# Fetching 128 single rows per round on one queue from byte offsets, and sharing layer-1 weight loads between two chunks of an expert

### What does this kernel compute?

```python
# x: (6250, 256), src, dst: 200000 edges, dst sorted; E = 64 experts, D = 256, H = 512, top 2
h = x * rsqrt(deg_out)[:, None]
m = segment_sum(h[src], dst, 6250) * rsqrt(deg_in)[:, None]     # gather 200000 rows, add by destination
y = m @ W_gc + b_gc + x @ W_res + b_res
vals, idx = top_k(y @ Wg + bg, 2); gates = softmax(vals)
# each expert e, on the tokens that chose it (12500 places over 64 experts):
h1 = gelu(xe @ w1[e] + b1[e]);  h2 = h1 @ w2[e] + b2[e]
y = y + sum(gates * h2)
y = batch_norm(y) * gamma + beta
out = layer_norm(x + y)
```

### What does the change do?

ScalarE multiplies a round's 128 node numbers by 1024 into a list of byte offsets (`row_off`). SyncE loads these into registers, 32 at a time, and issues all 128 row DMAs from a flat byte view of the table, with the register as the offset; ScalarE issues none. The copy into the ring is of all 128 rows and stands after group 1 of the round (group 5 in round 0). In the expert part, if an expert has two or more chunks, the first two go through layer 1 as one matmul of 256 columns per weight tile, in two halves of the hidden size, the Gelu takes both chunks at once, and layer 2 starts on the first half of both.

```diff
-        row_list = rng[0:1, :, 0:P].bitcast(I32)
+        row_list = rng[0:1, 0, 0:P].bitcast(I32)
+        row_off = sb("row_off", [1, 2, P], I32)
+        row_bytes = row_buf[:, :, :].bitcast(U8)
+        table_bytes = table.rearrange("n d -> (n d)").bitcast(U8)
...
-            def fetch_rows(it, par):
-                sp.wait_ge(listed, it * 16 + 16)
+            def fetch_rows(it, par, final=False):
+                sp.wait_ge(offsets_ready, it + 1)
                 sp.sem_inc(sp_starts, 1)
-                for b in range(SP_ROWS // BLOCK):
-                    sp.load(row_regs, row_list[0:1, par, b * BLOCK:(b + 1) * BLOCK])
-                    for r in range(BLOCK):
-                        home = row_buf[b * BLOCK + r:b * BLOCK + r + 1, par, :]
-                        sp.dma_start(home, row_of(sp, row_regs[r])).then_inc(sp_rows[b], 16)
-                for b in range(SP_ROWS // BLOCK):
-                    sp.wait_ge(sp_rows[b], it * (16 * BLOCK) + 16 * BLOCK)
+                if not final:
+                    list_rows(it + 1)
+                for b in range(P // BLOCK):
+                    _, offsets = nc.values_load_multi_w_load_instructions(
+                        row_off[0:1, par, b * BLOCK:(b + 1) * BLOCK], engines=[mybir.EngineType.SP], min_val=0,
+                        max_val=(N - 1) * ROW_BYTES, skip_runtime_bounds_check_because="the list of sources holds nodes")
+                    for r, offset in enumerate(offsets):
+                        p = b * BLOCK + r
+                        sp.dma_start(row_bytes[p:p + 1, par, :], table_bytes[bass.ds(offset, ROW_BYTES)].rearrange("(o e) -> o e", o=1)
+                                     ).then_inc(sp_rows, 16)
+                sp.wait_ge(sp_rows, it * (16 * P) + 16 * P)
                 sp.sem_inc(rows_there, 1)
...
-                act.load(row_regs, row_list[0:1, bass.ds(par, 1), r0:r0 + ACT_ROWS])
-                for r in range(ACT_ROWS):
-                    act.dma_start(ring(ROW_Q)[r0 + r:r0 + r + 1, CPG - 1, 0:D], row_of(act, row_regs[r])).then_inc(act_rows, 16)
...
+            def offsets(r, par):
+                act.wait_ge(listed, r * 16 + 16)
+                act.sem_inc(act_starts, 1)
+                act.activation(row_off[0:1, par, :] if isinstance(par, int) else row_off[0:1, bass.ds(par, 1), :], row_list,
+                               ACT.Copy, scale=float(ROW_BYTES)).then_inc(offsets_ready, 1)
+
+            def place_rows(it, par, first):
+                if not first:
+                    act.wait_ge(acc_added, it * RING)
                 act.wait_ge(rows_there, it + 1)
                 act.sem_inc(act_starts, 1)
-                act.activation(ring(ROW_Q)[0:SP_ROWS, CPG - 1, 0:D], row_buf[0:SP_ROWS, bass.ds(par, 1), :],
-                               ACT.Copy).then_inc(rows_placed, 1)
+                act.activation(ring(ROW_Q)[:, CPG - 1, 0:D], row_buf[:, bass.ds(par, 1), :], ACT.Copy).then_inc(rows_placed, 1)
...
-                    if q < ACT_TURNS:
-                        fetch_rows(it, par, q, first)
-                    if q == ACT_TURNS - 1:
-                        place_rows(it, par)
+                    if first and q == 0:
+                        offsets(1, 1)
+                    if q == (ROW_Q - 1 if first else PLACE_Q):
+                        place_rows(it, par, first)
+                        if more:
+                            offsets(it + 2, par)
...
+                with pe.If(nch > 1):
+                    for m in range(HK):
+                        for c in range(DK):
+                            last = pe.matmul(banks[2 + m // 2][:, m % 2 * 2 * P:(m % 2 + 1) * 2 * P], w1s[:, par, c, m * P:(m + 1) * P],
+                                             xgT[:, 0:2, c, :], start=c == 0, stop=c == DK - 1)
+                        if m % 2:
+                            last.then_inc(l1_done[m // 2], 1)
...
+                with act.If(nch > 1):
+                    for half in range(2):
+                        if half:
+                            act.wait_ge(l1_done[1], e + 1)
+                        for j in range(2 * half, 2 * half + 2):
+                            last = act.activation(h1[:, 0:2, j, :], banks[2 + half][:, j % 2 * 2 * P:(j % 2 + 1) * 2 * P], ACT.Gelu,
+                                                  bias=b1e[:, j:j + 1])
+                        last.then_inc(h1_ready[half], 1)
...
+                with pe.If(nch > 1):
+                    for half in range(2):
+                        pe.wait_ge(h1_ready[half], e + 1)
+                        for k in range(2):
+                            for m in range(2 * half, 2 * half + 2):
+                                last = pe.matmul(out_bank(k), h1[:, k, m, :], w2s[:, par, m, :], start=m == 0, stop=m == HK - 1)
+                            if half:
+                                last.then_inc(l2_done[k], 1)
```

More of the change, by code:

```diff
@@ L8 @@
 U32 = mybir.dt.uint32
+U8 = mybir.dt.uint8
 I16 = mybir.dt.int16
@@ L39 @@
 BLOCK = 32
-SP_ROWS = 96
-ACT_ROWS = 8
-ACT_TURNS = (P - SP_ROWS) // ACT_ROWS
+ROW_BYTES = 4 * D
+PLACE_Q = 1
 MAIN = 3
@@ L231, in graph_moe_kernel @@
         code_ready = sem("code_ready")
-        listed, list_read, sp_starts = sem("listed"), sem("list_read"), sem("sp_starts")
-        sp_rows = [sem(f"sp_rows{b}") for b in range(SP_ROWS // BLOCK)]
-        rows_there, rows_placed, act_rows = sem("rows_there"), sem("rows_placed"), sem("act_rows")
+        listed, offsets_ready, sp_starts = sem("listed"), sem("offsets_ready"), sem("sp_starts")
+        sp_rows, rows_there, rows_placed = sem("sp_rows"), sem("rows_there"), sem("rows_placed")
         idx_ready = sem("idx_ready")
@@ L260, in graph_moe_kernel @@
                                                               sem("xtra_scattered"))
-        xtra_all, pool_starts, act_starts = sem("xtra_all"), sem("pool_starts"), sem("act_starts")
+        xtra_all, pool_starts, act_starts, pe_starts = sem("xtra_all"), sem("pool_starts"), sem("act_starts"), sem("pe_starts")
         y2_in = [sem("y2_in0"), sem("y2_in1")]
@@ L286, in ring @@
             return ring_low[:, q, :, :] if q < RING // 2 else ring_high[:, q - RING // 2, :, :]
[L288 to L292, removed]
         def pool_chunks(q, final):
@@ L406, in weights, with list_rows @@
                 sp.dma_start(b2s[:, par, :], b2[bass.ds(e, 1), :].rearrange("o d -> (o d)").partition_broadcast(P)).then_inc(b2_in[par], 16)
-            row_regs = [sp.alloc_register(f"sp_row{r}") for r in range(BLOCK)]
-            def list_rows(it, par):
+            def list_rows(it):
                 at = it * (RING * CPG * P) + (ROW_Q * CPG + CPG - 1) * P
-                sp.dma_start(row_list[0:1, par, :], src[bass.ds(at, P)].rearrange("(o e) -> o e", o=1)).then_inc(listed, 16)
-            def fetch_rows(it, par):
-                sp.wait_ge(listed, it * 16 + 16)
+                sp.dma_start(row_list, src[bass.ds(at, P)].rearrange("(o e) -> o e", o=1)).then_inc(listed, 16)
+            def fetch_rows(it, par, final=False):
+                sp.wait_ge(offsets_ready, it + 1)
                 sp.sem_inc(sp_starts, 1)
-                for b in range(SP_ROWS // BLOCK):
-                    sp.load(row_regs, row_list[0:1, par, b * BLOCK:(b + 1) * BLOCK])
-                    for r in range(BLOCK):
-                        home = row_buf[b * BLOCK + r:b * BLOCK + r + 1, par, :]
-                        sp.dma_start(home, row_of(sp, row_regs[r])).then_inc(sp_rows[b], 16)
-                for b in range(SP_ROWS // BLOCK):
-                    sp.wait_ge(sp_rows[b], it * (16 * BLOCK) + 16 * BLOCK)
+                if not final:
[9 more added lines that the diff above has]
+                sp.wait_ge(sp_rows, it * (16 * P) + 16 * P)
                 sp.sem_inc(rows_there, 1)
@@ L426, in _ @@
             sp.wait_ge(nb_done, 1)
-            list_rows(0, 0)
+            list_rows(0)
             sp.wait_ge(table_first, 16)
@@ L430, in _ @@
             fetch_rows(0, 0)
-            list_rows(1, 1)
             fetch_rows(1, 1)
-            with sp.Fori(1, (STEPS - 1) // 2) as i:
+            with sp.Fori(1, (STEPS - 1) // 2 - 1) as i:
                 for par in range(2):
                     it = i * 2 + par
-                    sp.wait_ge(list_read, it - 1)
-                    list_rows(it, par)
                     sp.wait_ge(rows_placed, it - 1)
+                    sp.sem_inc(sp_starts, 1)
                     fetch_rows(it, par)
+            for par in range(2):
+                sp.wait_ge(rows_placed, STEPS - 4 + par)
+                fetch_rows(STEPS - 3 + par, par, par == 1)
             sp.wait_ge(slots_mm, 1)
@@ L679, in _, with step @@
             act.wait_ge(code_ready, 1)
[L681 to L692, removed]
-                act.load(row_regs, row_list[0:1, bass.ds(par, 1), r0:r0 + ACT_ROWS])
-                for r in range(ACT_ROWS):
```

(72 more changed lines are left out.)

### Where does the old version spend its time?

How to read it: one execution, slowest core, us unless ns; L and a number is a source line. 1 busy time by engine, 2 the same in 40 slices (tenths; PEclk the granted TensorE clock), 3 DMA queues, 4 the chain that set the end, 5 groups by cost and what they waited for, 6 DMA issues and landing times.

```text
span 4243.8 us, 57816 instructions
## 1 busy us (share of the span) xinstructions
PE 2168.3 (51%) x10250; PEld 1781.5 (42%) x10251; DVE 1225.4 (29%) x3115; ACT 439.9 (10%) x1390; POOL 1853.3 (44%) x1938
## 2 busy tenths in 40 slices
PE   8722223332334434544454445555555677887852
PEld 8622222222233323333343334444444567776741
DVE  9801111111112221222232223333333521212147
ACT  2000000000000000000000001001111122222203
POOL 0064444444544444445444444444444165555520
PEclk5566666666666666777677777777777789889986
DMA  6132222222222222222222222222222143444451
GB/s 206 62 95 63 60 60 64 66 66 63 73 67 72 67 65 61 71 67 75 72 64 72 64 71 67 70 71 72 72 73 71 57 136 128 151 148 142 147 178 61
DMA packets 211682, 361.84 MB, mean 85 GB/s; under 512 B 46696, under 2 KB 133558, under 8 KB 211534
## 3 DMA queue, kind: packets, MB, share of 16 engines
q0 software_dynamic: 92112, 226.49, 18.2%
q1 hardware_dynamic: 110266, 126.48, 9.3%
q10 hardware_dynamic: 9156, 7.48, 0.5%
HBM read 327.93 MB, written 57.52 MB: 91 GB/s over the span
## 4 chain that ended last, share of the span: by engine, by line
SPq 38%; issue 32%; PE 12%; another core or an unknown queue 6%; DVE 5%; DMA 3%; DVEq 2%; ACT 1%; PEld 0%; POOL 0%; ACTq 0%; PEldq 0%; POOLq 0%
SPq L420 25%; SPq L290 9%; PE bank L1379 4%; SPq L417 4%; PE bank L1373 4%; PE bank L1238 2%; PE bank L1258 1%; DMA row_buf<-table 1%; DMA rng<-in_src_dram 1%; DMA stage<-y 1%; PE bank L1364 1%; DVE stage L839 1%; ACT ring L737 1%; DVE acc L1156 0%
## 5 line engine op out<-in xcount | busy, mean ns | idle before, releaser
L516 POOL DMA_INDIRECT stage<-table,ring_idx x739 | 698.7, 945 | 1019.3 <-ACT ring_idx L638 726.8
L516 POOL DMA_INDIRECT ring<-table,ring_idx x792 | 748.9, 946 | 610.4 <-issue 226.8
L1258 PE MATMUL bank<-stage 128*128 128x257 f32 x1030 | 313.5, 470 | 727.8 <-ACT stage L702 591.6
L1258 PEld LDWEIGHTS bank<-stage 128*128 128x128 f32 x1030 | 244.7, 243 | 789.4 <-issue 680.7
L1258 PE MATMUL bank<-ring,hot 128*128 128x257 f32 x1056 | 299.6, 446 | 191.1 <-DVE hot L925 168.8
L1048 DVE TENSOR_TENSOR acc<-acc,bank 128x257 f32 x196 | 82.9, 423 | 966.2 <-remote 423.5
L1258 PEld LDWEIGHTS bank<-ring,hot 128*128 128x128 f32 x1056 | 236.0, 228 | 245.9 <-DVE hot L925 146.0
L1379 PE MATMUL bank<-stage,ring 128*128 128x256 f32 x976 | 262.8, 425 | 80.8 <-ACT ring L737 51.2
L551 POOL DMA_INDIRECT y<-ring,slots x192 | 195.7, 1019 | 212.2 <-DVE ring L1129 162.6
L1275 PE MATMUL bank<-ident,mS 128*128 128x128 f32 x98 | 29.4, 396 | 491.1 <-ACT mS L644 486.1
L1373 PE MATMUL bank<-ring,stage 128*128 128x128 f32 x1984 | 261.3, 290 | 31.2 <-issue 21.3
(11 more groups left out here) (231 smaller groups left out, 2921.1 us busy)
## 6 DMA issues: line engine op xcount, KB each, us to landing
stage<-in_L_gnn_w_dram SPq DMA_DIRECT2D x128, 512.0 KB
row_buf<-table SPq DMA_DIRECT2D x3072, 1.0 KB
stage<-table ACTq DMA_DIRECT2D x1024, 1.0 KB
ring<-table,ring_idx POOLq DMA_INDIRECT x792
y<-zeros SPq DMA_DIRECT2D x49, 256.0 KB, 2.1
stage<-y SPq DMA_DIRECT2D x14, 896.0 KB, 7.1
stage<-table,ring_idx POOLq DMA_INDIRECT x739
stage<-in_L_gnn_b_dram SPq DMA_DIRECT2D x64, 128.0 KB
```

The costliest lines, as they stand in the source:

```text
L516: pool.indirect_dma_start(out=ring(q)[:, j, 0:D], out_offset=None, in_=table[:, :], in_offset=bass.IndirectOffsetOnAxis(ap=ring_idx[:, q, ...
L1258: last = pe.matmul(bank[:, 0:D + 1], hots[:, j, :], ring(q)[:, j, :], start=j == 0, stop=j == n - 1)
```

### What were the times without the change?

| what | before |
|---|---|
| median of three runs | 4227.0 us (4222.48 to 4245.03) |
| profiled execution, its span | 4245.64 us, 4243.8 us |
| SyncE's row DMAs (L420) | 3072, from 211.0 to 3287.2 us |
| PE busy over the span | 2168.3 us (51%) |
| POOL (GpSimd) busy over the span | 1853.3 us (44%) |
| share of the last chain in L420, L290, L417 of SyncE | 25%, 9%, 4% |
| TensorE's idle time that ended with the copy of L702 | 591.6 us |
| PE busy from 2600 to 3000 us, from 3600 to 3980 us | 212.81 us, 309.91 us |
| DVE busy, ACT busy from 2600 to 3000 us | 130.26 us, 40.30 us |

### What was predicted before the run?

SyncE's instruction stream was taken to bound the edge part; rounds of 84 us instead of 96 save some 370 us over 31 rounds, the experts 10 to 20 us, giving 3850 us, 8 times in 10 between 3620 and 4170.

### Faster or slower?

The kernel now needs 1.5% more time.

| | before | changed |
|---|---|---|
| median | 4232.14 us (8 runs, 4222.48 to 4245.03) | 4297.24 us (8 runs, 4283.72 to 4304.69) |
| ratio to before, 95% interval | | 1.0148 (1.013 to 1.0166) |
| profiled execution, its span | 4245.64 us, 4243.8 us | 4276.27 us, 4274.5 us |

The same kernel differs between chips: the kernel before took 4294.28 us on the chip that ran the first four experiments, and 4234.17 and 4232.04 us beside the others. So each run is judged by what ran beside it.

What follows compares the result with a forecast made beforehand.

Steps and rivals of the forecast that it cites:

- What bounds the kernel: Edge part: SyncE's instruction stream sets the pace, 96.1 us for each of 32 rounds; GpSimd and TensorE have room.
- The price of a row: SyncE's row DMAs: 2.83 us falls to 0.70 us slow, 0.42 to about 0.27 us fast; round 84 instead of 96.
- ScalarE's indices: Edge part: ScalarE, rid of its 32 rows, hands out indices earlier; no size given.
- the sum: Edge round: 88 rows in 62 us, 40 in 11, register loads 2.1, waiting about 3: 84 us.
- The other side: Edge part: rows keep two slow pieces (1.4 us), round about 99 us, near 4310 us; slower by over 0.5%: 0.12.
- The experts: Expert part: TensorE is bound by columns, not weight loads; fewer, wider Gelus and small gaps may give 10 to 20 us.

Runs made afterwards that it cites:

- the first four experiments: Expert half alone on the kernel before: 4269.39 us; on the changed kernel, 32 rows back on ScalarE with late copy: 3956.51; late copy alone: 4238.41; half the gathers: 3440.22.

### Why was the prediction wrong?

The prediction was 3850 us, 3620 to 4170; measured were 4297.24 us, ratio 1.0148 (1.013 to 1.0166). Outright: the edge part's pace is set by SyncE's instruction stream, and two things kept it from getting shorter. The row got only 24% cheaper on average (1.00 to 0.76 us) and SyncE was given a third more rows, which together is 1.333 x 0.757 = 1.01 times the time; and ScalarE's copy of these rows was moved from after group 3 to after group 1, which costs 127 us. With the copy put back alone the kernel took 4168.40 us where the changed one took 4295.49 and the one before 4232.04. So the sign, slower and not faster, is the copy's; that the large gain is missing is the price of a row and the added rows.

**What bounds the kernel: right.** It was said that SyncE's stream sets a round. SyncE waits for nothing but some 1 us for its own rows in a round, and every edit that made its stream shorter or longer moved the time: one register instruction more for each row, 4742.05 us beside 4293.36; 32 rows fewer on SyncE with ScalarE issuing them and the copy after group 3, 3956.51 us where the same kernel with all 128 on SyncE took 4238.41. The Trainium skill (Perfetto Trace Analysis, DMA Optimizations) says that balancing DMAs across the engines that can issue them may help where the generation of descriptors, and not the DMAs' own time, is the bottleneck; these 282 us agree, and the change did the opposite.

**The price of a row: the step that failed.** The slow row was read, at one place some 8 to 11 us into a run of gathers, as four pieces of 0.70 us of which one would be left: 0.70 us slow and 0.27 us quick, for a round of 84 us. More than one piece was left, and the price grows with the time that gathers have run. From 10 to 20 us into a run a row fell from 3.40 to 2.22 us on average (most often from five pieces to three), from 20 to 30 us from 4.01 to 2.84 us. Only the fused register instruction went; the MOVE that hands the register to the DMA stayed, and it and the DMA take up to two pieces each. The quick row fell to 0.32 us. So the rows that fit into the slow time rose only from 32 to 38 a round, not to 88, and the other 90 take 28 us: 97.5 us instead of 84. Of these 13.5 us 3 are the copy's, for with the copy put back a round took 94.5 us; the price of a row is the other 10.5, and 10.5 x 32 = 336 us of the 447 us that the forecast was short by.

**ScalarE's indices: wrong in sign.** It was said that ScalarE, rid of its 32 rows, hands out indices earlier. It is in order, and from group 1 on it now waits for SyncE's last row, with the indices of four groups behind that wait. GpSimd stands in the meantime and then gathers without a pause: 10 runs of 28 and more gathers behind the first round, where the later copy has none. Late in a run SyncE's rows are dearest (2.84 us from 20 to 30 us, 0.70 in the first 10), so 1582 rows were fetched while gathers ran instead of 1834, and the row stream is 98 us longer; and 35 us of gathers instead of 12 are left over behind the last row, 23 of another 28 us. 98 + 28 us is the difference of the two spans, 4296.1 and 4169.7 us. No term of the sum had this.

**The other side: named, and near.** The strongest way to a slower kernel was two slow pieces a row and a round of 99 us, 4310 us. The round was 97.5 us and the time 4297.24 us, so that way was given too little weight. That it came so near is in part luck: some of its rows took three and four pieces, and without the moved copy, which it did not name, the kernel took 4168.40 us and was faster than before.

**The experts: right in kind, a little small.** Matmuls were called bound by their columns, not by weight loads, and 10 to 20 us were forecast. With the expert half alone changed the gain was 25 us (4269.39 beside 4294.28 us, ratio 0.9936, 0.9915 to 0.9958), and a matmul of twice the columns took 241 ns where the narrow one had taken 132.

### What carries over to other kernels?

Where an instruction queue is the bound, price the whole sequence that one DMA needs, deep in the worst stretch and not at its edge, before the saving is spent on more work for the same queue: with the copy late in both, 96 cheaper rows on SyncE and 32 on ScalarE made 3956.51 us, 128 on SyncE 4238.41. Then look for what will bound it next: of 378 us that the row stream lost there, 282 reached the end, because gathers were left over behind the last row. A wait in an in-order engine that also feeds others holds back all that it feeds behind it, and a diff that moves such a wait has to be priced for that alone; here it was 127 us. When a slow and a quick price of an instruction exist, find what switches between them, for the same row instructions took 97.5 us a round with all gathers and 71.1 with half of them.

### What was not expected of the hardware?

While GpSimd's indirect DMAs are in flight, SyncE's instructions, register moves among them, take one or two pieces of about 0.70 us each where they take 0.03 to 0.23 us otherwise. In the changed kernel the slow state begins 1.6 us after the first gather of a run (1045.43 and 1047.01 us) and outlasts that run of 31 gathers by 5 us (the last gather ends at 1083.9 us, rows are quick again from 1089.0 us). Halving the gathers nearly halves it: 38.5 us a round instead of 69.5. It is not SyncE's alone: in the kernel before, ScalarE's own fused register instructions, 44 ns in the median, took over 0.5 us in 118 of 1024 cases, 93 of them while gathers ran. By what path gathers slow a register move is open: no run here tells whether it is the fetch of instructions or something else, nor whether the issue of the gathers or their traffic does it, for both were halved together.

The Trainium skill (Trainium Kernel Development and Optimization, Key Constraints) says that DMAs issued from several engines' queues share the same 16 DMA engines and that spreading them saves only the issuer's time. The traces agree as to what was saved: with 32 rows on ScalarE the stream of SyncE shrank by 11.8 us a round, though the bytes were the same.
